# Another order of the calls in prologue, recurrence and hand-over of a Mamba and local-attention kernel

### Which function is being tuned?

```python
x_and_res = x @ W_in                      # 128 -> 2 x 256
u, res = split(x_and_res, 2)
u = silu(causal_conv4(u) + conv_b)
delta_r, Bm, Cm = split(u @ W_x, [64, 80])
delta = softplus(delta_r @ W_dt + b_dt)
deltaA = exp(delta[..., None] * A)        # 16 states
deltaB_u = delta[..., None] * Bm * u
for t in range(256):
    h = deltaA[t] * h + deltaB_u[t]
    y[t] = einsum('bdn,bn->bd', h, Cm[t])
y = (y + u * D) * silu(res)
return y @ W_out

# twice, per layer: h is x with half its features shifted by one token
q, k, v = split(h @ wqkv, 3)
q, k = rotary_xpos(l2norm(q) * q_scale, l2norm(k) * k_scale)
x = x + local_attention(q, k, v, window=64) @ wo
h = layernorm(shift_token(x)) * lg + lb
a, g = split(h @ w1 + b1, 2)
x = x + (a * gelu(g)) @ w2 + b2
```

### What was edited?

The arithmetic and the buffers are the same. In all four engines' programs the calls of the prologue, of the 32 states and of the hand-over stand in another order. The loop of slots has the same sequence of calls, but each turn of it starts at a later call, and what stood in front of that call in the first turn is written out ahead of the loop. Waits are added in `first_sets`, `decay_rates`, `head_res` and `broadcast_c`. The diff is cut; the states left out are reordered in the same manner.

```diff
@@ -502,6 +502,7 @@
 
             def first_sets():
 
+                pool.wait_ge(delta_done[1], 2 * PAIRS)
                 for k in range(2):
                     for n in range(2):
                         pool.memset(hT[k][n][:, 0:1].bitcast(FP32), 0.0)
...
@@ -568,14 +569,14 @@
             head_delta(0, 0, 1)
             head_delta(0, 1, 0)
             head_delta(0, 1, 1)
+            make_table(0, 0)
             weigh(0, 0)
-            make_table(0, 0)
+            weigh(0, 1)
             make_table(0, 1)
+            weigh(0, 2)
             make_table(1, 0)
+            weigh(0, 3)
             make_table(1, 1)
-            weigh(0, 1)
-            weigh(0, 2)
-            weigh(0, 3)
             weigh(0, 4)
             weigh(0, 5)
             head_keep(1)
...
+            weigh(0, 12)
             head_delta(1, 1, 1)
-            weigh(0, 12)
+            first_sets()
+            head_du(1, 1)
             weigh(0, 13)
-            head_du(1, 1)
             weigh(0, 14)
             weigh(0, 15)
+            low_part(0, wqkv_whole, wqkv, 0)
             weigh(1, 0)
             weigh(1, 1)
             weigh(1, 2)
+            weigh(1, 3)
+            weigh(1, 4)
...
@@ -639,7 +641,6 @@
                 if has(b + 1):
                     newton(b + 1, 1)
                     add_rotated(b + 1, 1, 1)
-                    scale_key(b + 1, 1)
 
         @block.scalar
         def _(act):
...
@@ -903,24 +904,25 @@
 
             def decay_rates():
 
+                act.wait_ge(s_w, ALL_W)
                 act.activation(a_neg[:, :, :], a_neg[:, :, :], ACT.Exp).then_inc(s_set_act, 1)
 
+            head_x(0, 0)
             cond_exp()
-            head_x(0, 0)
+            head_x(0, 1)
             head_square(0, 0)
-            head_x(0, 1)
             head_square(0, 1)
             head_rstd(0, 0)
             head_rstd(0, 1)
-            act.preload_act_table_set("silu_and_others")
             head_tap(0, 0)
             head_tap(0, 1)
+            act.preload_act_table_set("silu_and_others")
+            head_silu(0, 1)
             head_silu(0, 0)
-            head_gate(0, 0)
-            head_silu(0, 1)
+            head_rank(0, 1)
             head_rank(0, 0)
             head_gate(0, 1)
-            head_rank(0, 1)
+            head_gate(0, 0)
             act.preload_act_table_set("natural_log_exp_and_others")
             decay_rates()
             head_softplus(0, 0, range(HALVES))
...
+            keep_c(0, 14)
             high_part(wqkv_whole, wqkv, 1)
-            decay(0, 14)
-            keep_c(0, 14)
             decay(0, 15)
+            decay(1, 0)
             keep_c(0, 15)
+            decay(1, 1)
+            decay(1, 2)
+            keep_c(1, 0)
+            keep_c(1, 1)
...
+            decay(1, 9)
+            decay(1, 10)
+            decay(1, 11)
             tail_square(0)
-            decay(1, 9)
             keep_c(1, 9)
-            decay(1, 10)
             keep_c(1, 10)
+            decay(1, 12)
+            keep_c(1, 11)
+            decay(1, 13)
+            keep_c(1, 12)
             tail_rstd(0)
-            decay(1, 11)
-            keep_c(1, 11)
-            decay(1, 12)
-            keep_c(1, 12)
-            tail_modulate(0)
-            decay(1, 13)
             keep_c(1, 13)
             decay(1, 14)
+            tail_modulate(0)
+            decay(1, 15)
             keep_c(1, 14)
             squares(0, 0, 0)
             squares(0, 0, 1)
-            decay(1, 15)
             keep_c(1, 15)
-
+            squares(0, 1, 0)
             norms(0, 0)
-            squares(0, 1, 0)
             squares(0, 1, 1)
+            keep_v(0, 0)
+            keep_v(0, 1)
+            squares(1, 0, 0)
+            squares(1, 0, 1)
+            keep_key(0, 0)
             keep_query(0, 0)
-            keep_v(0, 0)
+            norms(0, 1)
             tail_square(LAST)
-            norms(0, 1)
-            keep_key(0, 0)
-            squares(1, 0, 0)
-            keep_v(0, 1)
+            exps(0, 0, 0)
             tail_rstd(LAST)
+            keep_key(0, 1)
+            exps(0, 0, 1)
             keep_query(0, 1)
-            squares(1, 0, 1)
-            exps(0, 0, 0)
-            keep_key(0, 1)
             squares(1, 1, 0)
-            exps(0, 0, 1)
             norms(1, 0)
             squares(1, 1, 1)
             exps(0, 1, 0)
+            exps(0, 1, 1)
+            keep_key(1, 0)
+            keep_query(1, 0)
+            norms(1, 1)
             keep_v(1, 0)
+            keep_v(1, 1)
+            keep_heads(0, 0)
+            keep_query(1, 1)
+            exps(1, 0, 0)
+            squares(2, 0, 0)
             for b in SLOTS:
...
                 if has(b):
                     keep_heads(b, 1)
                 if has(b + 1):
@@ -1079,6 +1066,28 @@
                     norm_rstd(b)
                 if has(b + 2):
                     keep_v(b + 2, 0)
+                    keep_key(b + 2, 0)
+                    keep_query(b + 2, 0)
+                if has(b + 1):
+                    exps(b + 1, 1, 1)
+                if has(b + 2):
+                    norms(b + 2, 1)
+                    keep_v(b + 2, 1)
+                if has(b):
+                    act.preload_act_table_set("gelu_and_others")
+                    gelu_rows(b, 0)
+                    gelu_rows(b, 1)
...
@@ -1420,21 +1428,22 @@
             head_conv(0, 0, 1, 1)
             head_conv(0, 0, 0, 2)
             head_conv(0, 0, 1, 2)
-            head_conv(0, 0, 0, 3)
+            head_conv(0, 1, 0, 1)
             head_conv(0, 0, 1, 3)
-            head_conv(0, 1, 0, 1)
             head_conv(0, 1, 1, 1)
             head_conv(0, 1, 0, 2)
             head_conv(0, 1, 1, 2)
             head_conv(0, 1, 0, 3)
             head_conv(0, 1, 1, 3)
-            mod_rest()
+            head_conv(0, 0, 0, 3)
+            select_rows()
+            head_split(0, 1)
             head_split(0, 0)
             head_positive(0)
-            head_split(0, 1)
+            mod_rest()
             head_positive(1)
+            head_du(0, 0)
             negate_rates()
-            head_du(0, 0)
             head_du(0, 1)
             product(0, 0)
             scan(0, 0)
...
@@ -1492,58 +1501,51 @@
             scan(1, 5)
...
-            shift_in(0)
+            tail_norm(0)
             product(1, 14)
             scan(1, 14)
+            shift_in(0)
             product(1, 15)
             scan(1, 15)
-
             rotate(0, 0, 0)
-            rotate(0, 0, 1)
             norm_sums(0, 0)
             shift_in(1)
+            rotate(0, 0, 1)
+            rotate(0, 1, 0)
+            rotate(0, 1, 1)
             tail_gate(LAST)
-            rotate(0, 1, 0)
+            rotate(1, 0, 0)
+            norm_sums(0, 1)
             tail_residual(LAST)
-            rotate(0, 1, 1)
-            norm_sums(0, 1)
-            rotate(1, 0, 0)
             maxima(0, 0, 0)
+            norm_sums(1, 0)
+            rotate(1, 0, 1)
+            maxima(0, 0, 1)
             tail_norm(LAST)
-            maxima(0, 0, 1)
             shift_in(2)
-            rotate(1, 0, 1)
-            norm_sums(1, 0)
+            keep_probs(0, 0, 0)
             rotate(1, 1, 0)
+            keep_probs(0, 0, 1)
             maxima(0, 1, 0)
+            maxima(0, 1, 1)
+            rotate(1, 1, 1)
+            norm_sums(1, 1)
             for b in SLOTS:
-                if has(b):
-                    keep_probs(b, 0, 0)
-                    keep_probs(b, 0, 1)
-                if has(b + 1):
-                    rotate(b + 1, 1, 1)
-                if has(b):
-                    maxima(b, 1, 1)
-                if has(b - 1):
-                    norm_out(b - 1)
-                if has(b + 1):
-                    norm_sums(b + 1, 1)
                 if has(b):
                     normalise(b, 0, 0)
                     keep_probs(b, 1, 0)
...
@@ -1626,6 +1639,9 @@
 
                 c = cols_of(f, h)
                 for k in range(HALVES):
+                    if (f, h) == (0, 0):
+                        pe.wait_ge(s_win, 16)
+                    pe.wait_ge(h_done[h], f + 1)
                     if f:
                         pe.wait_ge(cv_done[1][k], 2)
                     pe.matmul(res_banks(f, h)[k][:, c], w_in[:, INNER + k * 128:INNER + (k + 1) * 128],
@@ -1699,6 +1715,13 @@
             def broadcast_c(pair, n):
 
                 g = pair * STATE + n
+                if n == 0:
+
+                    pe.wait_ge(split_done[1], pair + 1)
+                if g == 0:
+                    pe.wait_ge(split_done[0], 1)
+                    pe.wait_ge(sr_done[1], 2)
+                    pe.wait_ge(s_made, 3)
                 after(pe, cs_done, g)
                 for _ in range(9 if g == 0 else 1):
                     last = pe.matmul(bC[:, :], sel[:, STATE + n, :], parts[pair][:, :], start=True, stop=True)
...
@@ -1980,186 +2003,169 @@
 
             pe.wait_ge(s_set_pool, 1)
             keep_busy(psum[5], 8)
+            head_transpose(0, 0)
```

(223 more changed lines are left out.)

76 lines of the change are left out of this document (19 added, 57 removed).

### Where does the old version spend its time?

One profiled execution on the slowest core, in us unless ns is written; L12 is line 12 of the kernel. 1 busy time (PEld: TensorE's weight loads), 2 busy tenths in 40 slices (PEclk: granted clock), 3 DMA queues, 4 the chain that ended last, 5 costly groups with the idle time before them and its releaser, 6 DMA issues. The chain is left out here.

```text
span 369.4 us, 6067 instructions; the slowest of 8 cores (366.2 to 369.4 us)
## 1 busy us (share of the span) xinstructions
PE 316.0 (86%) x1945; PEld 213.9 (58%) x1945; DVE 299.8 (81%) x504; ACT 258.1 (70%) x513; POOL 197.4 (53%) x237
## 2 busy tenths in 40 slices
PE   7978693997849796497869999999999999997965
PEld 6755241434314332153548788887888888886844
DVE  1767999899898999978788979979798897975612
ACT  1756593899664447232858798997979889796733
POOL 2103975578869989647673744545475453640000
PEclk9996799899887989989989999999999999999986
DMA  7780000000000000000000000000000000000000
GB/s 135 205 229 1 1 0 1 0 0 2 0 0 0 0 2 2 0 0 0 0 2 0 4 2 2 0 3 1 2 2 3 0 3 3 15 2 17 0 14 17
DMA packets 10335, 6.16 MB, mean 17 GB/s; under 512 B 4817, under 2 KB 9407, under 8 KB 10303
## 3 DMA queue, kind: packets, MB, share of 16 engines
q1 hardware_dynamic: 9863, 5.57, 6.0%
q0 software_dynamic: 144, 0.07, 0.3%
q10 hardware_dynamic: 296, 0.13, 0.1%
HBM read 5.31 MB, written 0.52 MB: 16 GB/s over the span
## 5 line engine op out<-in xcount | busy, mean ns | idle before, releaser
L494 POOL TENSOR_TENSOR hst<-hst,cs 128x1024 f32<-128x1024 f32 x32 | 75.3, 2357 | 34.2 <-DVE hst L1184 30.1
L1184 DVE TENSOR_TENSOR_SCAN hst<-dA,dbu 128x1024 f32<-128x1024 f32 x32 | 73.2, 2286 | 3.9 <-ACT dA L669 2.9
L1726 PE MATMUL bank<-hst,ident 128*128 128x512 f32 x128 | 66.2, 647 | 3.2 <-DVE z L1204 3.0
L861 ACT ACTIVATE pr<-bank,nb,rn 128x128 f32<-128x128 f32 x128 | 48.4, 468 | 3.9 <-DVE nb L1297 2.7
L1733 PE MATMUL bank<-wqkv,hT 128*128 128x512 f32 x144 | 49.1, 452 | 1.2 <-DVE rot_b L1270 1.2
L669 ACT ACTIVATE dA<-delta,a_neg 128x510 f32<-128x510 f32 x64 | 42.3, 710 | 5.9 <-DVE hst L1184 4.3
L530 POOL TENSOR_TENSOR rot_a<-rot_a,rot_b 128x512 f32<-128x512 f32 x32 | 40.8, 1279 | 7.5 <-DVE rot_b L1270 6.6
L1726 PEld LDWEIGHTS bank<-hst,ident 128*128 128x128 f32 x128 | 26.3, 208 | 30.8 <-issue 24.0
L678 ACT ACTIVATE cs<-bank 128x512 f32<-128x512 f32 x32 | 18.9, 590 | 34.1 <-PE bank L1704 18.1
L1174 DVE TENSOR_TENSOR dbu<-du,bank 128x1024 f32<-128x1024 f32 x32 | 39.3, 1227 | 4.3 <-PE bank L1696 1.6
L1696 PE MATMUL bank<-parts,sel 96*128 96x512 bf16 x32 | 13.8, 430 | 27.5 <-DVE dbu L1174 27.5
(11 more groups left out here) (185 smaller groups left out, 688.4 us busy)
## 6 DMA issues: line engine op xcount, KB each, us to landing
wqkv_whole<-in_wqkv SPq DMA_DIRECT2D x2, 768.0 KB, 6.6
w_whole<-in_w SPq DMA_DIRECT2D x2, 341.0 KB
wo<-in_wo SPq DMA_DIRECT2D x1, 512.0 KB
out<-so SPq DMA_DIRECT2D x4, 128.0 KB, 1.8
xin<-in_x SPq DMA_DIRECT2D x2, 128.0 KB, 3.2
w_in<-in_W_in SPq DMA_DIRECT2D x1, 256.0 KB, 5.9
wmod<-in_wmod SPq DMA_DIRECT2D x1, 256.0 KB, 4.6
xin<-in_x SPq DMA_DIRECT2D x1, 256.0 KB, 9.1
```

The costliest lines, as they stand in the source:

```text
L494: pool.tensor_tensor(tile, tile, cs[n % 2][:, :].unsqueeze(1).broadcast_to([128, HALVES, TOK]), ALU.mult).then_inc(hc_done, 1)
L861: last = act.activation(pr[hp][:, k, :], sc[hp][:, k * 128:(k + 1) * 128], ACT.Exp, scale=rn[e % 2][t][:, h:h + 1], bias=nb[hp][:, k:k + 1])
L1184: dve.tensor_tensor_scan(hst[n % RING][:, :, :].rearrange("p k s -> p (k s)"), dA[n % 2][:, :, :, :].rearrange("p k b s -> p (k b s)"), db ...
L1726: last = pe.matmul(yp[k][:, :], ident[:, :], hst[n % RING][:, k, :], start=(n == 0), stop=(n == STATE - 1))
```

### How fast was the old version?

| | before |
|---|---|
| time, median of 3 runs | 371.35 us (370.82 to 371.49) |
| time of the profiled execution | 371.21 us |
| its span on the slowest core | 369.4 us (cores 366.2 to 369.4) |
| TensorE matmul busy | 316.0 us, 86% of the span |
| VectorE busy | 299.8 us, 81% |
| ScalarE busy | 258.1 us, 70% |
| GpSimd busy | 197.4 us, 53% |
| mean granted TensorE clock, slowest core | 0.939 |

### Faster or slower?

The edit saved 0.8% of the run time.

The changed kernel takes 368.61 us (median of 20 runs, 365.58 to 373.25) where the kernel before takes 371.14 us (20 runs, beside it). The ratio is 0.992, with a 95% interval from 0.990 to 0.994, which is 3.0 us. It is that of the twelve runs of 365.58 to 368.66 us; in the other eight, of 372.3 to 373.3 us and so longer than the kernel before, one core took 370.6 us or more at a mean granted clock of 0.922.

A forecast was written before the change was run, and what follows sets the result against it. Limits in turn: a chain across ScalarE, VectorE and TensorE in the prologue, VectorE in the recurrence, TensorE in the slots. 371.35 - 0.7 - 1.9 - 1.5 = 367.2 us, between 362.0 and 372.5.

The forecast's parts named there:

- Prologue: Before the first product: table load behind the convolution's taps starts the convolution some 0.9 us earlier, selector cast mostly hidden; 0.7 us won.
- Recurrence: In the 32 states: the last scan's 1.90 us wait for a decay behind two square calls goes; 1.9 us won.
- A wait taken off the pacing engine: At the recurrence's last scan on VectorE: the 1.90 us wait for a decay, counted as 1.9 us off the time.
- Hand-over: Between 172 and 204 us: more independent work ahead of the last pair's tail fills idle time; 1.5 us won, least certain.
- The other side: In the hand-over: last pair's gate behind two more rotations delays the third item's rows and TensorE; 373.9 us, slower's chance 0.27.

### Why was the prediction right on the time and off in its terms?

The main cause of the gain is the end of the recurrence. Two waits of VectorE, 1.90 us of the last scan for a decay and 2.1 us of a copy that stood behind a GpSimd multiplication, went away, and TensorE's last sums moved ahead of the first item's products, so that the hand-over could use the time. These three moves alone, put into the kernel before, took it from 371.25 to 367.57 us (in the median of runs at 366.0 and 369.1); the new order of all 32 states took it to 367.41 us; with the new hand-over added it took 365.56 us. The new prologue gave 2.5 us of that back: with the whole change the ratio is 0.992, without the prologue's part 0.985.

The forecast was 4.1 us of gain, 0.7 in the prologue, 1.9 in the recurrence and 1.5 in the hand-over, and the medians give 2.5 us. On the slowest core the three measured a loss of 2.4 us and gains of 2.4 and 2.8 us. That the time still came within 1.4 us of the forecast is in part luck: a term wrong in its sign was covered by two that came out larger than forecast.

- **Prologue, forecast 0.7 us won: wrong in sign.** The forecast moved ScalarE's table load behind the convolution's taps, so that the convolution starts some 0.9 us earlier, and had VectorE's cast of the selector mostly hidden behind it. Both held: the start came 1.44 us earlier. What failed was to carry that gain through to the first product at full clock. The new order puts eight filler matmuls behind the first step-size product instead of ahead of it, so TensorE has less to do between 20 and 25 us (3.91 us busy in the profile instead of 4.61), and on the two latest cores its granted clock falls to the lower level, 1.2 GHz, from 24 to 34 us. There the same fillers take 3.76 us instead of 1.97, the sixteen ahead of the first row of B (eight before) take 5.52 us, and the first product starts at 36.10 us, against 31.00 us on a core whose clock was full from 16 to 35 us and 33.68 us before. The time is that of the slowest core.

  Whether a core's clock falls there is not settled by the order alone, as the core with 31.00 us is just as busy between 20 and 25 us (3.91 us). But in the profiles of five kernels with the old order in front of the first product (40 cores) no clock fell ahead of 27.0 us. With the new order (three kernels, 24 cores) it fell between 22.9 and 26.2 us on ten. With the modulation rows and their eight fillers of the trace ahead of the step sizes again it stayed full past 33 us on the six cores with a mean clock of 0.937 or more, and none of all eight had its first product after 32.35 us.

  The Trainium skill, TensorE: Matmul & The Clock Gate, Part 1, says that the activity window runs freely, so that the same kernel shows a different number of slow matmuls with its phase at the start; the trace agrees, as cores that run the same program, with the convolution starting within half a microsecond (13.33 and 13.82 us), had their clock fall between 11 and 12 us and between 23 and 24 us.
- **Recurrence, forecast 1.9 us: right in its mechanism, short in size.** The last scan's wait of 1.90 us is gone. That VectorE had almost no idle time left elsewhere was true and still missed 2.1 us, since a blocked copy counts as busy: 2.38 us for 255 columns, against 0.29 us when GpSimd is idle. That GpSimd blocks it is read from the times: on all sixteen profiled cores that have the copy at its old place it starts 0.11 us behind the start of GpSimd's multiplication and ends 0.15 us behind its end, and at its new place, beside an idle GpSimd, it is short. The Trainium skill, SBUF — State Buffer, section Who interferes with whom, says that VectorE in a two-port mode and GpSimd share a pair of ports, and that who issues first holds it for a whole instruction; the trace agrees with that order of start and end, though no row tells the copy's mode. Measured on the slowest core the recurrence is 2.4 us shorter, and 3.4 us with the old prologue in front, where the products wait 2.8 us for rows of B instead of 5.2.
- **A wait taken off the pacing engine was counted in full.** That is not so in itself: the same two moves on VectorE and ScalarE alone, without the sums, shortened the recurrence by 3.8 us and made the kernel 0.5% slower, as the gate then waited 4.96 us for twelve sums. The forecast was saved by a part of the change that it did not price, the place of the sums.
- **Hand-over, forecast 1.5 us: right in sign, small.** It is 2.8 us shorter on the slowest core (46.8 instead of 49.6 us), and 1.9 us of time by the experiments (365.56 us with the new hand-over behind the new recurrence, 367.41 us with the old one). It is not lost at the end of the slowest core: the step from the seventh to the eighth item's layer norm takes 16.2 us instead of 15.0, at a clock of 0.64 from 340 to 344 us where it had been full, but what follows takes 10.8 instead of 12.0 us.
- **The other side, 373.9 us through a later gate of the last pair,** did not come, though its first step did: two more rotations stand ahead of the gate, and it starts 7.8 us behind the last scan (172.39 us) instead of 4.5 (169.08 us). But VectorE's idle time between 172 and 204 us fell from 6.7 to 2.5 us, and TensorE's from 4.5 to 4.2: the hand-over is shorter all the same.

What stays open: which calls of the new prologue make the clock fall between 11 and 16 us on other cores (nine of the 32 profiled cores that have the new order up to there, none of the 40 that have the old), and what happens on the one core that takes 370.6 us or more in eight of the twenty launches of the changed kernel, as no trace holds such a core.

### What carries over to other kernels?

An earlier end of the pacing engine's stretch is worth only what the next stage can start with: before taking a wait off it, look at what the other engines still have queued in order behind their next stage's work, and move that with it. In a kernel that holds TensorE's clock with filler matmuls, their place in the order is part of the critical chain in two ways, by the time that they take at the lower clock and by the fall that they prevent or put off; look at all cores, as the slowest of them makes the time. And a long mean on a cheap operation hides a wait that no idle column shows.

### What did the runs show of the hardware?

- Cores that run one program differ by 5.1 us at the first product (31.00 and 36.10 us), nearly all of it through the clock: at the cast behind the convolution the two are 0.15 us apart (18.42 and 18.57 us). In the kernel before the eight cores were within 2.2 us (31.8 to 34.0 us).
- With sixteen filler matmuls of the trace taken away where the clock had already fallen, it stayed down for another 20 us on the slowest core (mean 0.52 instead of 0.74 from 35 to 55 us), though TensorE was busy for longer in that stretch (14.55 instead of 13.44 us), as its matmuls ran slower.
- A VectorE copy of 64x255 single-precision elements takes 0.29 us, and 2.38 us when it starts 0.11 us behind a GpSimd multiplication of 128x1024 (2.34 us), on all eight cores.
